# Quantised attention: preparing the weights one stage earlier, rounding the activations beside the heads

## The edit

The load, centring, scaling and splitting of the query, key and value weights move from the attention into the mixture. The loads are issued in the mixture's layer norm, the query and key weights ahead of the mixture's own; TensorE centres the 12 blocks behind the router's logits, and ScalarE writes them back whole (f32); the split into three parts runs in the expert loop, one job of 512 columns a step, on ScalarE and GpSimd. The rounding of the activations is cut into eight half-tensors. The first (K, first half) runs at the start of the block of heads, the others beside the heads, in three pieces each, one piece behind each head's scaling on VectorE; ScalarE makes their inputs at every third head. The heads now come with the 8 key heads first. Both blocks between the attention's layer norm and its heads are gone.

```diff
                 v = nc.vector
+                if beside is not None:
+                    beside.prepare(dve)
                 dve.wait_ge(logits_done, 1)
...
+class QuantWeights:
...
+        self.blocks = [(raw, s, q4, c) for raw, s, heads in ((self.raw_q, self.Q, H), (self.raw_k, self.K, G))
+                       for q4 in range(heads // 4) for c in range(DC)]
+        jobs = [(self.flat(raw, q4, c), [parts[:, r, c, q4 * HALF:(q4 + 1) * HALF] for r in range(3)], None)
+                for raw, s, q4, c in self.blocks for parts in ((self.wq_parts if s == self.Q else self.wk_parts),)]
+        jobs += [(self.raw_v[:, c, a:a + HALF], [self.wv_parts[:, r, c, a:a + HALF] for r in range(3)],
+                  lambda act: act.wait_ge(self.v_scaled, DC)) for c in range(DC) for a in range(0, G * P, HALF)]
+        self.splitter = Splitter(nc, rmem, "qa_w_split", jobs, rest, 4)
...
+    def load_qk(self, sp):
+        sp.dma_start(self.raw_q[:], self.g.dram["qa_wq"]).then_inc(self.qk_in, 16)
+        sp.dma_start(self.raw_k[:], self.g.dram["qa_wk"]).then_inc(self.qk_in, 16)
+
+    def load_v(self, sp):
+        sp.dma_start(self.raw_v[:], self.g.dram["qa_wv"]).then_inc(self.v_in, 16)
+
+    PREPARED = 10
+
+    def prepare(self, dve):
+
+        v, g = self.nc.vector, self.g
+        steps = Steps(dve, self.prepared)
+        steps.do(v.tensor_tensor(self.center[:], g.ident[:], g.head_mean_w[:], ALU.subtract))
+        for s in range(4):
+            steps.do(v.tensor_scalar(self.w_col[:, s, :], self.in_scale[:, s, :], self.w_scale[:, s:s + 1], None, ALU.mult))
+        steps.do(v.reciprocal(self.in_recip[:], self.in_scale[:]))
+        steps.do(v.reciprocal(self.smooth[:], self.smooth[:]))
+        steps.do(v.tensor_tensor(self.p_col[:], self.w_scale[:, 4:5], self.w_scale[:, 5:6], ALU.mult))
+        for at in (0, 2):
+            steps.do(v.tensor_scalar(self.head_ln[:, :, at:at + 1], self.head_ln[:, :, at:at + 1], self.SCALE, None, ALU.mult))
+
+    def multiply(self, pe, half):
+
+        if half == 0:
+            return
+        pe.wait_ge(self.prepared, self.PREPARED)
+        pe.wait_ge(self.qk_in, 32)
+        for i, (raw, s, q4, c) in enumerate(self.blocks):
+            if i >= 4:
+                pe.wait_ge(self.centred, i - 3)
+            for r in range(4):
+                last = self.nc.tensor.matmul(self.g.bank[4 + i % 4][:, r * P:(r + 1) * P], raw[:, q4, c, r, :], self.center[:],
+                                             start=True, stop=True)
+            last.then_inc(self.turned, 1)
+
+    def activate(self, act):
+
+        for i, (raw, s, q4, c) in enumerate(self.blocks):
+            act.wait_ge(self.turned, i + 1)
+            self.nc.scalar.mul(self.flat(raw, q4, c), self.g.bank[4 + i % 4][:], self.w_col[:, s, c:c + 1]).then_inc(self.centred, 1)
...
+    def scale_v(self, dve, c):
+
+        if c == 0:
+            dve.wait_ge(self.v_in, 16)
+        self.nc.vector.tensor_scalar(self.raw_v[:, c, :], self.raw_v[:, c, :], self.w_col[:, self.V, c:c + 1], None,
+                                     ALU.mult).then_inc(self.v_scaled, 1)
...
-        layer_norm(nc, g, "ln_f1", g.x, g.xn, loads=[(router[:], g.dram["f1_router"]), (w[:], g.dram["f1_w"])])
-        combined = gate(nc, g, mem, "f1", router, 1.0)
+        w_in = mem.sem("f1_w_in")
+
+        def load_more(sp):
+            quant.load_qk(sp)
+            sp.dma_start(w[:], g.dram["f1_w"]).then_inc(w_in, 16)
+            quant.load_v(sp)
+        layer_norm(nc, g, "ln_f1", g.x, g.xn, loads=[(router[:], g.dram["f1_router"])] + quant.small(), more=load_more)
+        combined = gate(nc, g, mem, "f1", router, 1.0, beside=quant)
...
+                pe.wait_ge(w_in, 16)
...
+                    quant.splitter.scalar_step(act, i)
+
+            @block.gpsimd
+            def _(pool):
+                for i in range(NH * N):
+                    quant.splitter.subtract_step(pool, nc.gpsimd, i)
...
+                    if i < DC:
+                        quant.scale_v(dve, i)
...
+class Grids:
+
+
+    def __init__(self, nc, g, mem, quant, xq):
+        self.nc, self.g, self.quant, self.xq = nc, g, quant, xq
+        self.jobs = [(s, n) for n in range(NH) for s in (quant.K, quant.Q, quant.V)] + [(quant.QX, n) for n in range(NH)]
+        self.low = mem.sbuf("qa_low", [P, 2, DC, HALF], BF16)
+        self.grid = mem.sbuf("qa_grid", [P, 2, DC, HALF], BF16)
+        self.wide = mem.sbuf("qa_wide", [P, DC, HALF])
+        self.low_made, self.steps, self.rounded = mem.sem("qa_low_made"), mem.sem("qa_grid_steps"), mem.sem("qa_rounded")
+        self.stepped = 0
+
+    def scale(self, act, j):
+
+        s, n = self.jobs[j]
+        if j >= 2:
+            act.wait_ge(self.rounded, j - 1)
+        for c in range(DC):
+            self.nc.scalar.mul(self.low[:, j % 2, c], self.g.xn[:, c, n * HALF:(n + 1) * HALF],
+                               self.quant.in_recip[:, s, c:c + 1]).then_inc(self.low_made, 1)
+
+    def round(self, dve, j, piece):
+
+        s, n = self.jobs[j]
+        v, half = self.nc.vector, slice(n * HALF, (n + 1) * HALF)
+        low, grid = self.low[:, j % 2], self.grid[:, j % 2]
+        if piece == 0:
+            dve.wait_ge(self.low_made, DC * (j + 1))
+            steps = Steps(dve, self.steps)
+            steps.count = self.stepped
+            fp8_grid(self.nc, steps, low, grid)
+            self.stepped = steps.count
+        elif piece == 1:
+            if j >= 1:
+                dve.wait_ge(self.rounded, j)
+            v.tensor_tensor(self.wide[:], low, grid, ALU.add).then_inc(self.steps, 1)
+            self.stepped += 1
+        else:
+            dve.wait_ge(self.steps, self.stepped)
+            dst = self.g.xn[:, :, half] if s == self.quant.QX else self.xq[:, s, :, half]
+            v.tensor_tensor(dst, self.wide[:], grid, ALU.subtract).then_inc(self.rounded, 1)
+
+    def wait(self, pe, s, n):
+
+        pe.wait_ge(self.rounded, self.jobs.index((s, n)) + 1)
+
...
+            if grids is not None:
+                grids.scale(act, 0)
+                grids.scale(act, 1)
...
+                    if grids is not None and j % 3 == 0 and j // 3 + 2 < len(grids.jobs):
+                        grids.scale(act, j // 3 + 2)
...
+            if grids is not None:
+                for piece in range(3):
+                    grids.round(dve, 0, piece)
...
+                if grids is not None and i // 3 + 1 < len(grids.jobs):
+                    grids.round(dve, i // 3 + 1, i % 3)
...
-            layer_norm(nc, g, "ln_a2", g.x, g.xn, weight=ln[:, 0, :], bias=ln[:, 1, :], twice=True, loads=[
-                (ln[:], g.dram["qa_ln"]), (in_scale[:], g.dram["qa_in_scale"]), (w_scale[:], g.dram["qa_w_scale"]),
-                (head_ln[:], g.dram["qa_head_ln"]), (smooth[:], g.dram["qa_smooth"]), (raw_q[:], g.dram["qa_wq"])])
...
+            layer_norm(nc, g, "ln_a2", g.x, g.xn, weight=ln[:, 0, :], bias=ln[:, 1, :], twice=True,
+                       loads=[(wp, g.dram["qa_wproj"][:, 0:H])])
...
-                    for n, s in enumerate((K, V, Q, QX)):
-                        lows, grids = low[:, n % 2], grid[:, n % 2]
-                        dve.wait_ge(low_made, DC * (n + 1))
-                        fp8_grid(nc, steps, lows, grids)
-                        steps.do(v.tensor_tensor(wide[:], lows, grids, ALU.add))
-                        v.tensor_tensor(xq[:, s] if s != QX else g.xn[:], wide[:], grids, ALU.subtract).then_inc(rounded, 1)
-                        dve.wait_ge(rounded, n + 1)
-                    dve.wait_ge(more_in, 48)
-                    for c in range(DC):
-                        steps.do(v.tensor_scalar(wv[:, c, :], wv[:, c, :], w_col[:, V, c:c + 1], None, ALU.mult))
...
-                    for i, (raw, parts, s, q4, c) in enumerate(blocks):
-                        if i >= 8:
-                            pe.wait_ge(rest_done, i - 7)
-                        for r in range(4):
-                            last = nc.tensor.matmul(g.bank[i % 8][:, r * P:(r + 1) * P], raw[:, 4 * q4 + r, c * P:(c + 1) * P],
-                                                    center[:], start=True, stop=True)
-                        last.then_inc(turned, 1)
...
-                            nc.scalar.mul(parts[:, 0, c, q4 * HALF:(q4 + 1) * HALF], g.bank[i % 8][:],
-                                          w_col[:, s, c:c + 1]).then_inc(first, 1)
-                        if i >= LAG:
-                            raw, parts, s, q4, c = blocks[i - LAG]
-                            act.wait_ge(rest_done, i - LAG + 1)
-                            nc.scalar.copy(parts[:, 1, c, q4 * HALF:(q4 + 1) * HALF], rests[:, (i - LAG) % RESTS]).then_inc(second, 1)
...
-                            nc.vector.scalar_tensor_tensor(out=rests[:, i % RESTS], in0=g.bank[i % 8][:], scalar=w_col[:, s, c:c + 1],
-                                                           in1=parts[:, 0, c, q4 * HALF:(q4 + 1) * HALF],
```

(152 more changed lines are left out.)

## The program it belongs to

```python
def _div_clamp_fp8(x, scale):
    y = jnp.clip(x.astype(jnp.float32) / scale, -FP8_MAX, FP8_MAX)
    y = y.astype(jnp.bfloat16).astype(jnp.float32)
    return _fp8_roundtrip(y)
...
def _ln(x, w, b):
    mu = jnp.mean(x, axis=-1, keepdims=True)
    var = jnp.mean(jnp.square(x - mu), axis=-1, keepdims=True)
    return (x - mu) * jax.lax.rsqrt(var + EPS) * w + b
...
def _fp8_linear_pertensor(x, wq, w_scale, in_scale):
    xq = _div_clamp_fp8(x, in_scale)
    return jnp.einsum('bsi,oi->bso', xq * in_scale, wq) * w_scale
```

## The kernel as it stood

| | before |
|---|---|
| median of 3 runs | 2265.86 us (2261.65 to 2267.53) |
| profiled execution | 2261.55 us, span 2259.5 us |
| mean granted TensorE clock | 0.931 |
| TensorE products, weight loads | 1928.2 us (85%), 1114.4 us (49%) |
| VectorE, ScalarE, GpSimd | 1114.0 us (49%), 1015.1 us (45%), 595.7 us (26%) |
| load of the mixture's weights, 3840 KB | 11.8 us from issue to landing |

### One profiled run, no edit

How to read it: one execution, slowest core, us unless ns; L and a number is a source line. 1 busy time by engine, 2 the same in 40 slices (tenths; PEclk the granted TensorE clock), 3 DMA queues, 4 the chain that set the end, 5 groups by cost and what they waited for, 6 DMA issues and landing times. The chain is left out here.

```text
span 2259.5 us, 27878 instructions
## 1 busy us (share of the span) xinstructions
PE 1928.2 (85%) x9804; PEld 1114.4 (49%) x9804; DVE 1114.0 (49%) x2178; ACT 1015.1 (45%) x2125; POOL 595.7 (26%) x676
## 2 busy tenths in 40 slices
PE   2897678988937999998999999999999999557976
PEld 0442336743414484485447754477544666323443
DVE  6658226914264493493246632366320141276747
ACT  1674124611127674672836637366321212133756
POOL 4414217400004342242512222122212060243101
PEclk9998888987978999999999999999988999677988
DMA  6621221010020000101000000000024222235200
GB/s 219 208 62 41 86 105 33 12 70 0 0 112 1 1 1 1 57 1 57 0 0 1 1 1 0 0 1 1 1 98 181 102 102 94 64 112 160 67 1 19
DMA packets 46789, 117.19 MB, mean 52 GB/s; under 512 B 8588, under 2 KB 27801, under 8 KB 40726
## 3 DMA queue, kind: packets, MB, share of 16 engines
q1 hardware_dynamic: 43580, 106.54, 14.1%
q0 software_dynamic: 3072, 8.87, 1.2%
HBM read 84.74 MB, written 30.51 MB: 51 GB/s over the span
## 5 line engine op out<-in xcount | busy, mean ns | idle before, releaser
L2497 PEld LDWEIGHTS bank<-qa_cross_probs_t,qa_vx 128*128 128x128 f32 x1024 | 123.9, 191 | 85.0 <-ACT qa_cross_probs_t L2123 85.0
L2115 ACT ACTIVATE qa_cross_probs<-bank,qa_cross_neg_max 128x512 f32<-128x512 f32 x128 | 88.0, 688 | 157.1 <-DVE qa_cross_neg_max L2084 157.0
L2497 PE MATMUL bank<-qa_cross_probs_t,qa_vx 128*128 128x128 f32 x1024 | 145.7, 285 | 4.8 <-ACT qa_cross_probs_t L2123 4.8
L2491 PE MATMUL bank<-qa_kx,qa_qx 128*128 128x512 f32 x256 | 130.6, 594 | 3.2 <-PEq L49 3.2
L2084 DVE TENSOR_REDUCE qa_cross_neg_max<-bank 128x1 f32<-128x512 f32 x128 | 88.5, 691 | 88.8 <-PE bank L2491 88.8
L2269 POOL TENSOR_TENSOR qa_cross_shifted<-qa_cross_low,qa_cross_grid 128x512 f32<-128x512 bf16 x32 | 36.9, 1152 | 278.7 <-DVE qa_cross_grid L2262 278.7
L395 DVE TENSOR_REDUCE ca_neg_max<-bank 128x2 f32<-128x1024 f32 x64 | 77.6, 1222 | 38.1 <-PE bank L319 38.0
L1879 ACT ACTIVATE f_hid<-bank,f_b 128x320 f32<-128x320 f32 x64 | 33.7, 527 | 131.6 <-PE bank L1829 131.6
L395 DVE TENSOR_REDUCE ia_neg_max<-bank 128x2 f32<-128x1024 f32 x64 | 77.4, 1221 | 25.7 <-PE bank L319 25.5
L1840 PE MATMUL bank<-f_w,f_hid 128*128 128x256 f32 (+1 forms) x384 | 88.9, 385 | 0.5 <-ACT f_hid L1879 0.5
L2017 POOL TENSOR_SCALAR qa_q<-qa_q,qa_head_ln 128x512 f32<-128x512 f32 x32 | 22.1, 692 | 252.6 <-DVE qa_q L2007 252.6
(11 more groups left out here) (529 smaller groups left out, 4486.2 us busy)
## 6 DMA issues: line engine op xcount, KB each, us to landing
f_w<-in_f_w SPq DMA_DIRECT2D x21, 1024.0 KB, 7.2
ca_k<-k_scratch SPq DMA_DIRECT2D x8, 768.0 KB, 5.9
ia_k<-k_scratch SPq DMA_DIRECT2D x8, 768.0 KB, 5.7
f_w<-in_f_w SPq DMA_DIRECT2D x1, 3840.0 KB, 11.8
k_scratch<-ca_k_parts SPq DMA_DIRECT2D x4, 768.0 KB, 3.7
ca_q<-q_scratch SPq DMA_DIRECT2D x8, 384.0 KB, 7.7
key_windows<-la_rows SPq DMA_DIRECT2D x12, 256.0 KB, 3.7
k_scratch<-ia_k_parts SPq DMA_DIRECT2D x4, 768.0 KB, 3.7
```

Source lines behind the costliest of these rows:

```text
L2115: nc.scalar.activation(probs[:, i % 3, cols], score_bank(i)[:, cols], ACT.Exp, bias=neg_max[:, i % 4, s:s + 1], accum_out=sums[:, i % 4, s ...
L2491: return nc.tensor.matmul(bank[:], qx[:, h, b * S + qt * P:b * S + (qt + 1) * P], kx[:, h // 2, b * SK:(b + 1) * SK], start=True, stop=True)
L2497: last = nc.tensor.matmul(bank[:, kk * P:(kk + 1) * P], vx[:, b * KC + c, h // 2 * HD:(h // 2 + 1) * HD], probs_t[:, c, :], start=(c == 0) ...
```

## Measured

New time over old: 0.9822, so faster.

| | before | after |
|---|---|---|
| median | 2264.01 us (2261.65 to 2267.53, 4 runs) | 2224.59 us (2220.34 to 2226.18, 4 runs) |
| ratio | | 0.9822, 95% interval 0.9801 to 0.9842 |
| span of the profiled execution | 2259.5 us | 2218.2 us |
| mean granted TensorE clock | 0.931 | 0.941 |
| VectorE, ScalarE, GpSimd busy | 1114.0, 1015.1, 595.7 us | 1121.8, 1022.2, 646.2 us |

The kernel is 39.4 us faster by the medians. The same lines of the page for the kernel after, now in slices of 55.5 us: TensorE's gap, a 3 and a 7 in slices 11 and 12 of before (counted from 0), is a 7 and an 8, and GpSimd, idle in slices 8 to 11 of before, works in slices 9 and 10.

The account below looks back on a forecast made before the run. The prediction took work in series between the attention's layer norm and the first head as the bound; its terms, -46.5 + 5.5 + 5 - 1 = -37 us, gave 2229 us, range 2218 to 2241.

Parts of the forecast that it names:

- the gate's term: Gate between logits and turning: 13 us of centring, against 7.58 us of idle TensorE, holds it up about 5.5 us.
- The heads start about 7 us behind the layer norm: Between attention's layer norm and first head: only a block start and one half-tensor stay ahead, saving 46.5 us of 53.6.
- In the expert loop nothing: Expert loop: no cost counted, since TensorE is full and the other engines have room for a split a step.
- About 1 us back: Mixture's layer norm: no longer waits for the experts' weights, which returns about 1 us.
- In the first half's heads 5 us lost: First half's heads: ScalarE's twelve scalings and VectorE's 24 us of rounding, with two factor buffers, cost 5 us.
- The other side: Half-tensor rounding: VectorE's passes stretch 1.3 us each beside GpSimd, 52 us if heads wait, ending near 2281 us; slower 0.03.

## Afterwards

### Why the prediction was right

The kernel got faster because the work between the attention's layer norm and its heads, which stood in series with everything, now runs beside other work: the stretch fell from 53.6 to 7.5 us, and the median by 39.4 us. Both halves of the change carry it: with only the weights prepared in the mixture (rounding as before, in its block) the kernel took 2236.1 us against 2262.8 us for the kernel before, measured beside it, 26.7 us less; with only the rounding beside the heads 2247.9 us, 14.9 us less. Their sum, 41.5 us, is near the 39.4 us of both. Both of these kernels have the key heads first, as the whole change has; what that order is worth by itself was not tried.

The prediction, 2229 us against a measured 2224.6 us, added its terms up to -37 us; up to the first scores the two traces give -37.7 us. That it is so near is in part luck: the gate's term was 2.4 us too high, and 2.2 us in the attention's layer norm were missing.

- *The heads start about 7 us behind the layer norm, 46.5 us saved.* Right: 7.5 and 46.1 us. It was read from the length of a whole tensor's rounding (6.84 us, halved), its two scalings (1.1 us) and an estimate of 2.5 us for the block's start; the trace after has 3.9, 1.4 and 2.2 us for the three.
- *The centring does not fit into TensorE's idle 7.6 us in the gate and holds it up by 5.5 us.* The mechanism was right, the net too large. The turning came 6.1 us later behind the router's products (from 14.2 to 20.3 us), but in this execution the granted clock over the 18 products that spread the gate's weights behind it was 0.87 of 2.4 GHz on average instead of 0.50 (1.2 GHz), and they took 4.6 instead of 7.8 us: 3.1 us remained.
- *In the expert loop nothing.* Right: a step is bound by TensorE's 5.15 us in both; the 20 steps took 105.96 and 105.22 us, although VectorE's second product there went from 0.69 to 1.53 us in 16 of the steps and GpSimd worked 43 us in it.
- *About 1 us back because the mixture's layer norm no longer waits for the experts' weights.* Right: 1.4 us.
- *In the first half's heads 5 us lost: ScalarE gains twelve scalings and loses the value weights' split, and VectorE's rounding makes it late with a head's factor, which has only two buffers.* Right in sum (73.6 to 78.8 us), as a balance: with the rounding in a block of its own and the value weights split in the mixture the block takes 69.6 us (4.0 less than before), and the rounding beside it costs 9.2. The size is in part luck. ScalarE's scalings are there: with VectorE's passes left out they cost 3.9 us. The other cause is hardly there: ScalarE waited 1.1 us in all for VectorE to free a factor. VectorE's passes alone cost 6.9 us all the same, by another way: they stretch GpSimd's subtractions, and ScalarE waited 3.9 us for GpSimd's remainders instead of 0.6 us without the rounding (7.0 us with VectorE's passes alone).
- *The other side: VectorE's short passes stretch beside GpSimd by some 1.3 us each, all on the path, 52 us.* The stretch is there, the price is not. The row it was read from (1.92 us) holds two operations, and two of the kind took 0.62 us at 790.57 us, with GpSimd idle: 1.3 us is the stretch of both together, 26 us in all by the same count. VectorE's three short passes took 0.82 to 1.03 us on average in the window with GpSimd's splitting, against 0.43 us alone, the two long ones 1.23 and 1.29 us against 1.23, and 8.2 of the 9.2 us of delay had come by the twelfth of 24 heads, during which GpSimd's splitting ends. GpSimd pays as well: its second subtraction rose from 1.16 to 1.57 us, its bias from 0.69 to 1.09 us, and both fell back (1.16, 0.69) when VectorE's passes alone were left out; the block of heads then took 73.5 us.
- *Not foreseen:* the attention's layer norm took 2.2 us longer. TensorE stood idle for 3.99 instead of 3.50 us ahead of it, and its first 8 products took 5.37 instead of 3.67 us, at a granted clock of 0.68 on average instead of 1.00. That appears wherever the weights are prepared in the mixture (four kernels, 0.68 in each), and not with the weights put back alone (3.52 us idle, 3.67 us, 1.00). Why the change of block takes half a microsecond longer there was not tried.

How a head is held up, in the timeline of the kernel after: VectorE's short passes (L2067, L2068; 0.43 us alone) and GpSimd's second subtractions (L484; 1.16 us without the rounding) stretch. Behind a stretched one (2.14 us) GpSimd comes late with the next remainder (L480), ScalarE waits 1.03 us for it, then does its two scalings (L2090), and only then the square (L2168) that TensorE has been waiting for, 2.69 us:

```profile
673.72 2.14 POOL L484 TENSOR_TENSOR qa_wp_parts<-qa_self_rest,qa_wp_parts 128x512 bf16<-128x512 f32 x1
...
675.84 0.69 POOL L2201 TENSOR_SCALAR qa_k<-qa_k,qa_head_ln 128x512 f32<-128x512 f32 x1
...
676.18 0.75 DVE L2189 SCALAR_TENSOR_TENSOR qa_k<-bank,qa_head_ln,qa_rstd 128x512 f32<-128x512 f32 x1 [1.34 <-ACT qa_rstd L2176]
676.50 1.15 POOL L480 TENSOR_TENSOR qa_self_rest<-qa_v,qa_wp_parts 128x512 f32<-128x512 f32 x1
676.85 1.09 DVE L2067 TENSOR_SCALAR qa_low<-qa_low 128x1024 bf16<-128x1024 bf16 x1
677.61 1.34 POOL L484 TENSOR_TENSOR qa_wp_parts<-qa_self_rest,qa_wp_parts 128x512 bf16<-128x512 f32 x1
677.68 0.62 ACT L472 CAST qa_wp_parts<-qa_self_rest 128x512 bf16<-128x512 f32 x1 [1.03 <-POOL qa_self_rest L480]
677.97 1.26 DVE L2068 TENSOR_SCALAR qa_grid<-qa_low 128x1024 uint16<-128x1024 uint16 x1
678.21 1.33 ACT L2090 ACTIVATE qa_low<-x_normed,qa_in_recip 128x512 bf16<-128x512 f32 x2
...
679.44 0.57 ACT L2168 ACTIVATE qa_sq<-bank 128x512 f32<-128x512 f32 x1
...
680.07 1.97 PE L2154 MATMUL bank<-qa_sq,head_mean_w 128*128 128x512 f32 x2 [2.69 <-ACT qa_sq L2168]
```

The Trainium skill, "SBUF — State Buffer", section "SBUF: two separate sides", says that VectorE and GpSimd share one pair of ports, which an operation takes for its whole length while the other engine's waits; on VectorE's side it counts operations in a two-port mode and those with two inputs from SBUF. By that rule, the traces agree: in the expert loop VectorE's product with two SBUF inputs rose from 0.69 to 1.53 us in the steps in which GpSimd was subtracting, while in the heads its scaling with one input from PSUM (L2189 above) took 0.75 us with GpSimd at work all the while, and 0.75 us on average with no rounding beside the heads.

### What to carry to other kernels

A stretch in which engines take turns and nothing else runs is worth nearly its whole length once its work finds a place where another engine is the limit: here 46 us left, and some 8 us net came back elsewhere. Look for that place by what bounds it: the expert loop, bound by TensorE, took 16 jobs of splitting for nothing, while the heads, where ScalarE and GpSimd were already busy for 19.0 and 20.0 of 20 us (727 to 747 us of the kernel before), charged 9 us for rounding that takes 24 us in a block of its own. And where GpSimd is busy, price VectorE's work beside it by rows in which both run, on both engines, and count the operations that a row holds.

### What was not expected of the hardware

- The filler in the gate gave back part of its own price: with the centring ahead of it, the spreading of 18 products took 4.58 us at a granted clock of 0.87 on average, where it took 7.83 us at 0.50 without. It is not sure to: of the four kernels with the centring there, three took 4.58 to 4.63 us (0.86 to 0.87) and one 7.58 us (0.52). What differs in that one was not tried.
- The delay by the other engine shows inside an operation's duration, not as idle time in front of it: GpSimd's second subtraction in the heads has 0.0 us of idle time ahead of it and a mean of 1.57 us, for what takes 1.16 us without VectorE's rounding.
